# A shared feed-forward moved from the attention stage to the router tail and the experts, its weights stationary for 512 tokens

**Profile.** The page is one execution under the profiler, slowest core; times in us unless marked ns, Lnnn a source line. Parts: engine busy times, 40 slices in busy tenths (PEclk is TensorE's granted clock), DMA queues, the critical chain, the costliest instruction groups (busy, mean ns, idle before and its releaser), DMA issues. The chain is left out here.

```text
span 448.2 us, 8537 instructions
## 1 busy us (share of the span) xinstructions
PE 368.5 (82%) x1872; PEld 258.0 (58%) x1872; DVE 281.9 (63%) x1017; ACT 137.8 (31%) x452; POOL 312.0 (70%) x392
## 2 busy tenths in 40 slices
PE   0869599889979968988999989888999989999200
PEld 0768497778868846667656544454554545655100
DVE  5799988999998999996444334344343343433144
ACT  2143013325423443753333322322323323323000
POOL 7989699499759833133678678878878788887510
PEclk9989979989998999999999999999999999999755
DMA  7999930000000000001599999999999998545589
GB/s 277 391 385 353 336 112 12 15 14 14 12 15 12 15 13 26 26 26 39 131 254 272 256 247 231 242 253 239 235 244 245 245 246 191 84 86 74 59 233 341
DMA packets 42318, 72.86 MB, mean 163 GB/s; under 512 B 4912, under 2 KB 31024, under 8 KB 42160
## 3 DMA queue, kind: packets, MB, share of 16 engines
q1 hardware_dynamic: 30000, 55.21, 36.5%
q0 software_dynamic: 12288, 17.31, 22.4%
HBM read 55.19 MB, written 17.31 MB: 162 GB/s over the span
## 5 line engine op out<-in xcount | busy, mean ns | idle before, releaser
L482 POOL DMA_INDIRECT routed_sum<-prod,dest x64 | 101.5, 1586 | 32.1 <-issue 12.9
L1239 PE MATMUL bank<-w_sb,xn 128*128 (+1 forms) x256 | 92.5, 484 | 0.3 <-ACT xn L974 0.3
L468 POOL DMA_INDIRECT qT<-token_rows,src x64 | 68.0, 1062 | 25.6 <-issue 19.5
L782 DVE TENSOR_SCALAR prod<-bank,gate 128x256 f32<-128x256 f32 x64 | 31.0, 484 | 82.3 <-PE bank L1260 55.7
L372 POOL TENSOR_TENSOR kv<-kT 128x256 f32<-128x256 f32 (+1 forms) x128 | 67.7, 559 | 1.6 <-PE bank L1036 1.6
L1239 PEld LDWEIGHTS bank<-w_sb,xn 128*128 128x128 f32 x256 | 43.4, 189 | 34.5 <-issue 20.2
L982 ACT ACTIVATE ge<-bank 128x176 f32<-128x176 f32 x64 | 20.3, 318 | 122.5 <-PE bank L1239 122.5
L536 DVE TENSOR_TENSOR prod<-bank,qT 128x128 f32<-128x128 f32 (+1 forms) x192 | 51.3, 321 | 3.1 <-PE bank L1036 2.5
L1034 PE MATMUL bank<-kv,T 128*128 128x192 f32 x128 | 36.4, 369 | 16.3 <-DVE prod L536 15.4
L1260 PE MATMUL bank<-wb_sb,xn 48*128 (+1 forms) x128 | 44.5, 428 | 0.0
L773 DVE TENSOR_TENSOR he<-ge,bank 128x176 f32<-128x176 f32 x64 | 21.6, 338 | 36.3 <-ACT ge L982 35.8
(11 more groups left out here) (121 smaller groups left out, 666.8 us busy)
## 6 DMA issues: line engine op xcount, KB each, us to landing
w_sb<-in_wa SPq DMA_DIRECT2D x64, 480.0 KB, 5.2
routed_sum<-blank SPq DMA_DIRECT2D x2, 2176.0 KB, 19.8
wb_sb<-in_wb SPq DMA_DIRECT2D x64, 48.0 KB, 4.9
token_rows<-rows SPq DMA_DIRECT2D x16, 136.0 KB, 1.7
T<-in_taps SPq DMA_DIRECT2D x4, 512.0 KB, 7.8
T<-routed_sum SPq DMA_DIRECT2D x4, 512.0 KB, 5.0
kT<-routed_sum SPq DMA_DIRECT2D x4, 512.0 KB, 5.6
out<-kT SPq DMA_DIRECT2D x4, 512.0 KB, 4.2
```

The costliest lines, as they stand in the source:

```text
L468: pool.indirect_dma_start(out=xe[:, s, :], out_offset=None, in_=xf_dram, in_offset=bass.IndirectOffsetOnAxis(ap=src[:, j:j + 1], axis=0), ...
L482: pool.indirect_dma_start(out=acc_dram[i], out_offset=bass.IndirectOffsetOnAxis(ap=dest[:, j:j + 1], axis=0), in_=ye[:, j % YE_R, :], in_o ...
L1239: last = pe.matmul(HH[j % 2][:, 0:2 * FI], lhsT=xeT[:, j % 2, k, :], rhs=w_sb[:, r, k * 2 * FI:(k + 1) * 2 * FI], start=k == 0, stop=k == 1)
```

**Old kernel.**

| what | value |
|---|---|
| time, median of 3 runs | 451.11 us (450.63 to 451.48) |
| the profiled execution | 449.98 us, span 448.2 us |
| TensorE busy | 368.5 us (82%) |
| VectorE busy | 281.9 us (63%) |
| ScalarE busy | 137.8 us (31%) |
| GpSimd busy | 312.0 us (70%) |
| mean DMA rate | 163 GB/s |

**Reference program.**

```python
x = x + _L0_xattn_ref(ctx_2048, ctx_2048, _layernorm(x), ssm_kernel, D, 8)
x = x + _L0_ffn_ref(_layernorm(x), gate_w, w1, w2, w3, sw1, sw2, sw3)

# in _L0_ffn_ref
xf = x.reshape(-1, D)                      # 2048 x 256
scores = jax.nn.softmax(xf @ gate_w.T, axis=-1)
gate_vals, idx = jax.lax.top_k(scores, TOPK)        # 6 of 64
...                                        # buf: the first 128 tokens of each expert
xe = xpad[buf]                             # 64 x 128 x 256
h = jax.nn.silu(jnp.einsum('ecd,eid->eci', xe, w1)) * jnp.einsum('ecd,eid->eci', xe, w3)   # 176 hidden
ye = jnp.einsum('eci,edi->ecd', h, w2)
...                                        # routed: gated sum over a token's experts
z = jax.nn.silu(xf @ sw1.T) * (xf @ sw3.T) @ sw2.T  # shared, 352 hidden
return (routed + z).reshape(Bb, Tt, D)
```

**Change tried.** The shared feed-forward leaves the attention stage. Its weights become the stationary operand and 512 tokens (one group) move, so that the hidden values come out transposed already. There are 12 blocks: 4 groups by 3 slices of hidden units (128, 128, 96). Gate and up of the first 6 blocks run beside the last router tiles, the other 6 and all 16 down projections in 40 pieces over the first 56 experts. The transposed token rows of all tiles stay in the space of the context `kT`. The buffers in PSUM for transposed rows, transposed hidden values and down results of the experts become single, and the loops over the experts are unrolled. The gathers and scatters take their indices from `slot_token` directly, without the copies to `src` and `dest`.

```diff
+        PIECES = [("z", t) for t in range(4)]
+        for n in range(EARLY, FM * GROUPS):
+            PIECES += [(unit, n, k) for unit in ("g", "u") for k in range(2)]
+            if n == FM * 3 - 1:
+                PIECES += [("z", t) for t in range(4, 8)]
+        PIECES += [("z", t) for t in range(8, B)]
...
+            return PIECES[e * len(PIECES) // SPREAD:(e + 1) * len(PIECES) // SPREAD] if e < SPREAD else ()
...
-        XT, HH, HT, YE = bank[0:2], bank[2:4], bank[4:6], bank[6:8]
+        XT, HT, HH, YE, Z = bank[0], bank[1], bank[2:4], bank[4], bank[7]
...
+            def early(n):
...
+                pool.wait_ge(g_out, n + 1)
+                pool.tensor_tensor(th, th, g, ALU.mult).then_inc(half_done, 1)
+                pool.wait_ge(half_done, n + 1)
+                pool.wait_ge(u_out, n + 1)
+                pool.tensor_tensor(hs[0:rows_of, m, :], th, u, ALU.mult).then_inc(hs_early, 1)
...
-            def gated_shared(t, j):
-
-                dve.wait_ge(th_ready, t + 1)
-                if later(t):
-                    dve.wait_ge(hm_ready, t)
-                dve.scalar_tensor_tensor(gs[:, :], th[:, :], 1.0, UG[:, 0:FS], ALU.add, ALU.mult).then_inc(gs_ready, 1)
...
+            def early(n):
...
+                act.activation(th, G[0:rows_of, :], ACT.Tanh, scale=0.5).then_inc(th_ready, 1)
+                act.activation(g, G[0:rows_of, :], ACT.Copy).then_inc(g_emptied, 1)
+                act.wait_ge(th_ready, n + 1)
+                act.activation(th, th, ACT.Identity, scale=0.5, bias=half[0:rows_of, 0:1]).then_inc(g_out, 1)
+                act.wait_ge(u_done, n + 1)
+                act.activation(u, U[0:rows_of, :], ACT.Copy).then_inc(u_out, 1)
...
+            def gate_or_up(unit, n, k):
...
+                last = pe.matmul(out[0:rows_of, :], lhsT=sw13_sb[:, k, col + m * P:col + m * P + rows_of],
+                                 rhs=kT[:, g, k * GB:(k + 1) * GB, :].rearrange("p j c -> p (j c)"),
+                                 start=k == 0, stop=k == 1)
...
+            def down_shared(t):
...
+                for m in range(FM):
+                    rows_of = min(P, FS - m * P)
+                    last = pe.matmul(Z[:, (t % 2) * L:(t % 2 + 1) * L], lhsT=HS[g % 3][0:rows_of, m, j * P:(j + 1) * P],
+                                     rhs=sw2_sb[0:rows_of, m, :], start=m == 0, stop=m == FM - 1)
...
             for u in range(LEFT, B):
-                run((stage_rank, u), (stage_up, u + 1), (stage_router, u + 2), (stage_gate, u + 2))
-                if u == LEFT:
-                    run((stage_down, u - 1))
-                if u >= B - 2:
-                    late_down(u - B + 2 + LEFT)
-                run((stage_table, u), (stage_xf, u + 3), (stage_hidden, u))
+                n = u - LEFT
+                run((stage_rank, u), (stage_router, u + 2))
+                if n < EARLY:
+                    if n == 0:
+                        pe.wait_ge(x2_done, GB * (GROUPS - 1))
+                    for k in range(2):
+                        gate_or_up("g", n, k)
+                run((stage_table, u), (stage_xf, u + 3))
+                if n < EARLY:
+                    for k in range(2):
+                        gate_or_up("u", n, k)
...
                     if later(b * BLK + j):
                         down(*shift(b, j, -1))
+                    shared(b * BLK + j)
```

More of the change, by code:

```diff
@@ L54 @@
 FR = FI - P
+FM = 3
+FN = GB * P
+EARLY = 6
+SPREAD = 56
 def build(nc, x, ctxT, taps, dskip, gateT, wa, wb, sw13, sw2, out):
@@ L146, in build @@
         ye = prod[:, :, :, :].rearrange("p r a c -> p r (a c)")[:, :, 0:L]
[L148 to L152, removed]
+        qT_rest = qT[:, :, :, :].rearrange("p g a c -> p (g a c)")[:, XR * ROW:XR * ROW + 3 * FN].rearrange(
+            "p (r c) -> p r c", c=FN)
+        prod_rows = prod[:, 0:3, :, :].rearrange("p r a c -> p r (a c)")
+        SG = (qT_rest, prod_rows)
+        T_flat = T[:, :, :].rearrange("p h l -> p (h l)")
+        HS = [T_flat[:, i * FM * FN:(i + 1) * FM * FN].rearrange("p (m c) -> p m c", c=FN) for i in range(2)] + [
+            kv[:, :, :, :].rearrange("p r a c -> p (r a c)").rearrange("p (m c) -> p m c", c=FN)]
+        SILU = T_flat[:, 2 * FM * FN:].rearrange("p (r c) -> p r c", c=FN)
         A0 = kT[:, :, :, :].rearrange("p g a c -> p (g a c)").rearrange("p (t d) -> p t d", d=L)
@@ L159, in build @@
         TRA, TRB = bank[3], bank[4]
[L160 to L163, removed]
+        G, U = bank[5], bank[6]
+        ATT = [(G, U)] * (GROUPS - 1) + [Y[0:2]]
         LOGIT = TRB[:, 3 * P:3 * P + E]
@@ L223, in build, with xfT, hs_of, pieces @@
         POOL_LEAD = 5
[L225 to L231, removed]
+        def xfT(t, k=slice(0, 2)):
+            g, j = divmod(t, GB)
+            return kT[:, g, :, :].rearrange("p (k j) c -> p k j c", k=2)[:, k, j, :]
+        def hs_of(n):
+            return HS[n // FM % 3], n % FM
+        def pieces(e):
+            return PIECES[e * len(PIECES) // SPREAD:(e + 1) * len(PIECES) // SPREAD] if e < SPREAD else ()
         def tile_at(g, h, ticks):
@@ L304, in _ @@
                     sp.dma_start(xf_dram[bass.ds(t * P, P), :], rows[:, j, :]).then_inc(stored[j], 16)
-            with sp.Fori(2, E // BLK) as b:
+            for b in range(2, E // BLK):
                 for j in range(BLK):
                     sp.wait_ge(e_down, (b - 2) * BLK + j + 1)
-                    sp.sem_inc(sp_held, 1)
                     load_weights(b, j)
+            sp.wait_ge(z_added, B // 2)
             for i, A, adds in ((1, A1, E // 2 - 1), (0, A0, E // 2 + 1)):
@@ L420, in between @@
                     scale2(g - 1)
[L421 to L424, removed]
             def group(g):
@@ L449, in _ @@
                 sum_i(H * GROUPS + n)
-            hidden(LEFT)
-            add_shared(LEFT - 2)
             scale2(GROUPS - 1)
-            for u in range(LEFT, B):
-                if u + 1 < B:
-                    hidden(u + 1)
-                if u == LEFT:
-                    add_shared(u - 1)
+            for n in range(EARLY):
+                early(n)
             def fetch(b, j):
                 e, s = b * BLK + j, j % XR
-                pool.wait_ge(src_ready, e + 1)
                 if later(e, XR):
@@ L498, in _ @@
             pool.wait_ge(s_acc0, 32)
+            pool.wait_ge(table_step, 5)
             for j in range(FETCH):
                 fetch(0, j)
-            experts(0)
-            with pool.Fori(1, E // BLK - 1) as b:
+            for b in range(E // BLK):
                 experts(b)
-            experts(E // BLK - 1)
             pool.sem_inc(last_add, 1)
@@ L646, in rank_onehot, with gated_shared, add_shared, shared @@
                                   ).then_inc(rank_hot_ready, 1)
-            def gated_shared(t, j):
-                dve.wait_ge(th_ready, t + 1)
-                if later(t):
-                    dve.wait_ge(hm_ready, t)
-                dve.scalar_tensor_tensor(gs[:, :], th[:, :], 1.0, UG[:, 0:FS], ALU.add, ALU.mult).then_inc(gs_ready, 1)
-            def add_late(t):
-                dve.wait_ge(down_done, t + 1)
-                dve.tensor_tensor(X[:, t, :], X[:, t, :], LATE[(t - LEFT) % len(LATE)], ALU.add).then_inc(late_added, 1)
+            def gated_shared(n):
+                m = n % FM
+                rows_of = min(P, FS - m * P)
+                hs, _ = hs_of(n)
+                dve.wait_ge(silu_ready, n - EARLY + 1)
+                dve.wait_ge(u_done, n + 1)
+                dve.tensor_tensor(hs[0:rows_of, m, :], SILU[0:rows_of, n % 2, :], U[0:rows_of, :], ALU.mult
+                                  ).then_inc(hs_ready, 1)
+            def add_shared(t):
+                dve.wait_ge(z_done, t + 1)
+                dve.tensor_tensor(X[:, t - 1:t + 1, :], X[:, t - 1:t + 1, :], Z[:, :].rearrange("p (t d) -> p t d", d=L),
+                                  ALU.add).then_inc(z_added, 1)
+            def shared(e):
+                for piece in pieces(e):
+                    if piece[0] == "z" and piece[1] % 2:
+                        add_shared(piece[1])
+                    if piece[0] == "u" and piece[2] == 1:
+                        gated_shared(piece[1])
             STEPS = ((3, 1, largest), (7, 1, rank_of_choice), (3, 2, negative),
                      (5, 0, one_over), (5, 1, scores), (5, 2, best), (6, 0, best_experts), (6, 1, experts_out),
-                     (6, 2, choose), (8, 0, ranks), (4, 1, gated_shared), (8, 2, rank_onehot),)
+                     (6, 2, choose), (8, 0, ranks), (8, 2, rank_onehot),)
             def between(g, h, place):
@@ L730, in run @@
                         step(t, t % GB)
-            run((ranks, LEFT - 1), (gated_shared, LEFT), (rank_onehot, LEFT - 1), (one_over, LEFT), (scores, LEFT), (best, LEFT), (best_experts, LEFT), (experts_out, LEFT),
-                (choose, LEFT))
+            run((ranks, LEFT - 1), (rank_onehot, LEFT - 1), (one_over, LEFT), (scores, LEFT), (best, LEFT),
```

(157 more changed lines are left out.)

158 lines of the change are left out of this document (45 added, 113 removed).

**Forecast.** It took nearly full TensorE to bound the experts and VectorE the attention stage and router tail. 451 + 24 (experts) - 15 (attention, tail, entry) = 460, put at 458 us for unrolled code; range 446 to 468.

**Effect.** Run time stayed within half a per cent, up by 0.38%.

The change made the kernel slower by 0.4%: 452.3 us (median of 20 runs, 450.06 to 456.96) against 450.35 us before (20 runs, 448.09 to 451.81), ratio 1.0038, 95% interval 1.0021 to 1.0056. The profiled execution of after took 455.02 us (span 453.3), 2.7 us more than its median; that of before was at its median. So of the 5.1 us between the two spans some 3 us are spread, and single stages are read with that in mind.

A forecast was written before the change was run, and what follows sets the result against it.

The forecast's parts named there:

- The experts need 64 x 2.80 + 45 us, so 20 of 45 us are hidden and the stage grows by 24 us.: Expert stage: TensorE work of 2.80 us an expert plus 45 us of shared matmuls, 228 us with waits against 204.
- its last 2 us: Expert stage: unrolled code may shorten an expert, which lowered the forecast from 460 to 458 us.
- Waits on gathers and scatters are 20 us, because the transfers fill the DMA engines.: Expert stage: some 20 us go to waits on gathers and scatters, whose transfers fill the DMA engines to 0.95.
- The attention stage gives 10 us, set by VectorE.: Attention stage, up to 168 us: VectorE, not TensorE, sets the gain; losing gated products and late adds saves 10 us.
- The tail and the entry give 5 us.: Router tail and entry to the experts: VectorE's lighter load makes them 5 us shorter.
- The other side: 445 us, if the experts absorb nearly all and the rest gets 22 us shorter.: Whole kernel: attention and tail 22 us shorter, expert waits absorb all but 16 us, 445 us; faster had chance 0.22.

**Why the forecast went wrong.**

The forecast was 458 us, 7 us slower; it came out 1.95 us slower. The direction held and the time lay inside the range of 446 to 468, the size did not hold, and two steps behind it missed in opposite directions: so it is partly luck that the range held.

**The main cause of the outcome**: two terms cancel. The attention stage got 8.4 us shorter, and the router tail, where half of the gate and up work now stands on the chain, 8.3 us longer. The experts took in 47 us of shared matmuls at next to no cost, for zeros in the second down matmul took 0.4 us an expert off TensorE: without the shared matmuls the changed kernel took 454.3 us, without the zeros 468.0. With GpSimd's products and the up matmuls of the tail cut from 512 columns to 8 the kernel took 444.5 us against 450.2 for the kernel before on that chip; with them whole, 452.3. That is where the gain of the attention stage went.

**"The experts need 64 x 2.80 + 45 us, so 20 of 45 us are hidden and the stage grows by 24 us."** This is the step that failed. The stage did not grow by 24 us but by 3.5 between the first and the last scatter, and by 6.5 from the first transposes to the last down matmul. The 45 us were right (47.4 measured), and so was the thought that the added work hides in the waits first. What missed was the 2.80 us of TensorE an expert, which stood a little below the 2.88 read from the trace. The diff pads the second down matmul from 48 rows to 128 with zeros, and I read that as nothing. With it an expert without shared work takes 2.48 us of TensorE, not 2.88, since the weight loads of 48 rows, and the full ones behind them, no longer idle 0.33 us each. The unrolled loops, to which the forecast gave its last 2 us, took nothing off: with 48 rows they ran at 2.88 us. By the distances of up matmuls in the trace, a gate or up piece adds 0.86 us and a down piece 1.30: 64 x 2.48 + 24 x 0.86 + 16 x 1.30 = 200 us, which lies under the 207 us that scatters and gathers took anyway. With the 48 rows put back in the changed kernel the time was 468.0 us and the stage 228 us, the length that I had forecast. With the padding alone in the kernel before nothing was gained (451.1 against 450.3 us), and with the shared pieces left out of the changed kernel nothing either (454.3 us). Padding makes the room, the pieces fill it, and each without the other is worth nothing or is a loss.

**"Waits on gathers and scatters are 20 us, because the transfers fill the DMA engines."** The size was fair, the cause was wrong in the main. GpSimd needs 1.59 us to issue a scatter, 1.06 for a gather and 0.3 before each: 3.27 us an expert without any wait. Against the 2.88 us of TensorE that alone is 56 x 0.39 = 22 us. The 3.27 us stayed when the DMA share was 0.50 (384 to 404 us) and not 0.95, so full DMA engines do not make them; all longer distances between scatters together came to 4.6 us. This is read from the trace; no run made GpSimd faster.

**"The attention stage gives 10 us, set by VectorE."** Right in kind and nearly in size: 8.4 us. TensorE fell from 14.0 to 9.4 us of 14 in the stretch from 98 to 112 us and VectorE stayed at 13.7. That VectorE sets the stage is read from this; no run tested it.

**"The tail and the entry give 5 us."** Wrong in sign: they took about 8. I counted VectorE's own instructions, and not what else sits between one tile's table and the next. Two things do in the changed kernel. GpSimd's products of 512 columns hold up VectorE's copies of six values (1260 ns for a cast that took 652 in the kernel before and takes 161 when the products are cut): 4.4 us of the tail, and 2.8 us of the kernel's time. The two up matmuls, 1.7 us a tile, stand on TensorE between a table and the next ranks: 4.5 us, by a run that cut them to 8 columns too. Moving them ahead of the table instead made it 454.5 us, since the table then waits for them.

**"The other side: 445 us, if the experts absorb nearly all and the rest gets 22 us shorter."** Its half about the experts came true, by the padding; its half about the tail did not.

**Open**: from first to last scatter the changed kernel took 3.5 us more than before, and without the pieces it was 4.3 us. So the pieces are not the reason. By the trace GpSimd waits longer before its scatters for the rows that VectorE scales: from 224 to 400 us these waits came to 6.4 us, 13.2 without the pieces and 0.3 in the kernel before. The single buffers or the order of waits on VectorE may be behind it, or the spread of single executions; five profiled executions of the changed kernel and its variants with the padding gave 207.8 to 211.9 us, the one of the kernel before 206.7. No run took this apart.

**What to carry to other kernels.**

Before work is moved onto a full engine, ask whether its busy time is work or the form of its instructions: here 0.4 us of every 2.88 us went away with zeros. Then ask what really holds the stage's pace, for only the room below that pace is free. In a latency chain such as a router tail count what each engine puts between two steps, small copies under a neighbour's long instruction included, and not its sum of busy time.

**What the runs showed of the hardware.**

- A matmul whose stationary operand has 48 rows cost more than the same with 128 rows, 80 of them zeros: two weight loads idle 0.33 us each, 0.39 us an expert in all. The Trainium skill, page "TensorE: Matmul & The Clock Gate", section "LDWEIGHTS (loading the stationary operand)", says that the number of rows doesn't change the load's time. For the load itself that is so here (0.29 us for two loads of 48 rows, 0.30 for two of 128); what changed is whether it ran ahead of the matmul in front.
- GpSimd issued a scatter of 128 rows in 1.59 us and a gather in 1.06, whether the DMA share was 0.95 or 0.50.
- A copy of 6 values a partition on VectorE took 1.12 to 1.26 us beside a GpSimd product of 512 columns, and 0.15 to 0.17 us without it.
- With TensorE less busy at the end of the attention stage (7.4 us of 14 from 154 to 168) its mean granted clock was 0.66 there, against 0.96 before. Windows of after:

```profile
162.00:166.00 4.00, 0.70 (x10) 0.59 (x10) 3.46 (x18) 1.10 (x4) 0.72 (x1) 0.93 0.10 35
166.00:170.00 4.00, 4.00 (x8) 1.99 (x9) 3.62 (x14) 1.61 (x5) 0.49 (x2) 0.50 0.11 35
```

  The clock was 0.50, 1.2 GHz, when the first gate matmuls ran, after a stretch in which TensorE had been busy for 0.70 us of 4. They took 3.73 us (166.72 on), those of the next tiles 1.88 to 2.20. From the table of tile 9 to that of tile 10 it took 10.1 us, before 8.2, and 10.1 too with the products and the up matmuls cut; what part of the 1.9 us is the clock's was not run.
- The same came back at the entry to the experts. TensorE was busy for 0.49 us of the 6 from 205 to 211, and before for 5.40, when the last shared down projections ran there. Windows from 211 to 217 us, of before and then of after:

```profile
211.00:217.00 6.00, 5.53 (x26) 3.75 (x26) 2.33 (x15) 1.90 (x7) 4.47 (x6) 1.00 0.38 104
```

```profile
211.00:217.00 6.00, 5.05 (x12) 3.11 (x13) 1.02 (x7) 1.08 (x3) 4.78 (x5) 0.53 0.41 109
```

  The up matmuls of the first two experts took 4.30 us, not 2.53. The first scatter came 0.45 us later than before.
